# A two-layer decoder kernel: the first layer as an unrolled pipeline over batches, with the key and value stores on GpSimd's DMA queue

**Profile.** The page is one execution under the profiler, slowest core; times in us unless marked ns, Lnnn a source line. Parts: engine busy times, 40 slices in busy tenths (PEclk is TensorE's granted clock), DMA queues, the critical chain, the costliest instruction groups (busy, mean ns, idle before and its releaser), DMA issues.

```text
span 527.2 us, 11653 instructions
## 1 busy us (share of the span) xinstructions
PE 406.7 (77%) x4580; PEld 246.8 (47%) x4580; DVE 325.9 (62%) x678; ACT 259.3 (49%) x392; POOL 79.3 (15%) x151
## 2 busy tenths in 40 slices
PE   1889988453533999989898998885887995389997
PEld 0456656432310255555555555553443442247775
DVE  3465264434463889998899999841598884722211
ACT  1156265130200377877887877884245664033331
POOL 3332133402100000000000010000352410200000
PEclk9999999865555599999999999998788999579999
DMA  7905963751005504554444455300000000002221
GB/s 265 341 10 172 342 223 124 294 123 50 0 16 138 137 22 105 111 108 117 99 94 126 121 115 104 81 2 1 0 2 1 1 0 0 0 22 73 67 63 38
DMA packets 29967, 48.89 MB, mean 93 GB/s; under 512 B 6248, under 2 KB 19616, under 8 KB 27616
## 3 DMA queue, kind: packets, MB, share of 16 engines
q1 hardware_dynamic: 21808, 33.44, 24.8%
q10 hardware_dynamic: 8016, 14.75, 7.4%
q0 software_dynamic: 96, 0.05, 0.0%
HBM read 36.12 MB, written 12.11 MB: 91 GB/s over the span
## 4 chain that ended last, share of the span: by engine, by line
PE 37%; DVE 30%; ACT 10%; issue 5%; SPq 1%; POOL 1%; DMA 1%; ACTq 0%; POOLq 0%; DVEq 0%
DVE tC L996 18%; PE ps L1448 6%; PE ps L1457 5%; ACT arena L981 4%; PE ps L911 4%; PE ps L869 3%; PE ps L1108 2%; ACT arena L1207 2%; DVE xhN L185 1%; PE ps L895 1%; PE ps L199 1%; PE ps L1118 1%; PE ps L303 1%; PE ps L1109 1%; ACT arena L967 1%
## 5 line engine op out<-in xcount | busy, mean ns | idle before, releaser
L996 DVE TENSOR_REDUCE tC<-ps 128x1 f32<-128x512 f32 x256 | 158.8, 683 | 25.4 <-PE ps L869 25.2
L981 ACT ACTIVATE arena<-ps 128x1024 f32<-128x1024 f32 x128 | 129.1, 1023 | 28.3 <-PE ps L895 24.4
L911 PE MATMUL ps<-arena 128*9 128x128 f32 x2048 | 80.8, 276 | 9.8 <-ACT arena L981 8.9
L869 PE MATMUL ps<-arena 64*128 64x512 bf16 x256 | 67.0, 412 | 8.8 <-DMA arena<-q_stack 8.0
L911 PEld LDWEIGHTS ps<-arena 128*9 128x9 f32 x2048 | 43.4, 90 | 26.9 <-ACT arena L981 16.1
L895 PE MATMUL ps<-arena 64*128 64x128 bf16 x1024 | 55.5, 220 | 0.0
L895 PEld LDWEIGHTS ps<-arena 64*128 64x128 bf16 x1024 | 40.5, 95 | 12.5 <-issue 2.3
L869 PEld LDWEIGHTS ps<-arena 64*128 64x128 bf16 x256 | 18.1, 94 | 47.8 <-issue 27.3
L1504 ACT ACTIVATE arena<-ps,EC 128x512 f32<-128x512 f32 x32 | 22.0, 688 | 34.0 <-PE ps L1448 34.0
L199 PE MATMUL ps<-K,xhN 128*128 128x128 f32 x24 | 7.1, 450 | 39.4 <-DVE xhN L185 39.4
L1546 DVE SCALAR_TENSOR_TENSOR xN<-ps,small,xN 128x128 f32<-128x128 f32 x32 | 9.0, 344 | 41.0 <-PE ps L1457 41.0
(11 more groups left out here) (249 smaller groups left out, 580.1 us busy)
## 6 DMA issues: line engine op xcount, KB each, us to landing
k_parts_d<-arena ACTq DMA_DIRECT2D x4, 1536.0 KB, 7.7
arena<-k_parts_d SPq DMA_DIRECT2D x32, 192.0 KB
v_units<-arena ACTq DMA_DIRECT2D x4, 1152.0 KB, 7.5
arena<-v_units SPq DMA_DIRECT2D x16, 288.0 KB
arena<-in_ctx_t SPq DMA_DIRECT2D x4, 1024.0 KB, 6.6
arena<-in_ctx SPq DMA_DIRECT2D x8, 512.0 KB, 10.2
arena<-k_parts_d SPq DMA_DIRECT2D x32, 128.0 KB
arena<-in_w SPq DMA_DIRECT2D x16, 256.0 KB, 2.9
```

What stands on the lines that cost most here:

```text
L869: pe.matmul(bank(ring_bank("chunk", c)), q_of(n, 0)[rows, g_, :], k_slot[u][rows, g_, k_ * BANK:(k_ + 1) * BANK], start=True, stop=True).t ...
L911: m = pe.matmul(ps[32 * h_:32 * h_ + PV_COLS, 6 * BANK:6 * BANK + 128], v_slot[u][:, kt * HQ * PV_COLS + h_ * PV_COLS:kt * HQ * PV_COLS + ...
L981: act.activation(p_ring[k2 % 4], ps[:, 2 * BANK * (k2 % 2):2 * BANK * (k2 % 2) + 2 * BANK], ACT.Exp).then_inc(sem("exp1"), 1)
L996: v.tensor_reduce(chunk_max[n % 2][:, at:at + 1], bank(ring_bank("chunk", c)), AX.X, ALU.max, negate=True).then_inc(sem("max_taken"), 1)
```

**Timings so far.**

- time, median of 3 runs (lowest to highest): 531.71 us (531.05 to 532.0)
- profiled execution: its time, its span: 529.03 us, 527.2 us
- busy in the span: TensorE, VectorE, ScalarE, GpSimd: 77%, 62%, 49%, 15%
- chain that ended last, share: TensorE, VectorE, ScalarE: 37%, 30%, 10%

**Task.**

```python
# L0_xattn: one head, width 128, 2048 keys
logits = (q @ kernel_q + bias_q) @ (ctx @ kernel_k + bias_k).T / sqrt(128) + mask
out = softmax(logits) @ (ctx @ kernel_v + bias_v)
# L0_attn: weights normalized; per batch a softmax over the 8x8 head features, through the positions
q, k, v = (query @ normalized(w).T for w in (w_q, w_k, w_v))     # q, k also normalized per head
attn = softmax(einsum('bnsh,bnsk->bnhk', q, k / sqrt(S)), axis=3)
out = (0.5 * query + 0.5 * einsum('bnhk,bnsk->bnsh', attn, v) @ normalized(w_o).T) / sqrt(0.5)
# L0_ffn: each position mixed with the one before it
xr, xk = (mu * x + (1 - mu) * x_prev for mu in (mu_r, mu_k))
out = sigmoid(xr @ W_r.T) * (square(relu(xk @ W_k.T)) @ W_v.T)
# L1_xattn: 16 heads of width 8, the same 2048 keys
q, k, v = query @ Wq + bq, ctx @ Wk + bk, ctx @ Wv + bv
out = (softmax(q @ k.T / sqrt(8) + mask * -1e9) @ v) @ Wo + bo
x = x + L0_xattn(layernorm(x)); x = x + L0_attn(layernorm(x)); x = x + L0_ffn(layernorm(x))
x = x + L1_xattn(layernorm(x)); x = x + L1_attn(layernorm(x)); x = x + L1_ffn(layernorm(x))
```

**Modification.** The first layer no longer loops. Its four batches are written out as four rounds; in round i, TensorE, ScalarE, VectorE and GpSimd each get, in a fixed order, the first cross attention of batch i, the scores and the key and value projections of batch i+1, the self-attention of batch i-1, and the feed-forward and the second layer's queries of batch i-2. What these two last ones leave over (self-attention of batch 3, feed-forward and queries of batches 2 and 3) stands between the 24 chunks that go ahead of the second cross attention. The helpers named a_, f_ and q_ hold the old instructions of the self-attention, feed-forward and query projection, for one batch (128 columns instead of 512). Layernorms go by batch. The square root of the head norms goes from ScalarE to GpSimd as a power, the sigmoid becomes a tanh of the same argument halved, and two subtractions and sums of the softmax go into the exponential. The stores of keys and values move to GpSimd's queue; the constant rows of the key slots are loaded by DMA instead of being written by GpSimd. Key slots are loaded as soon as the batch buffers that they overlay are free. The second cross attention from its first step of the column loop on, and all that follows, is as before.

```diff
+            l0_load_turned(sp, 0)
+            sp.wait_ge(sem("in_mask0"), 16)
+            l0_load_natural(sp, 0)
+            l0_load_turned(sp, 1)
+            l0_load_natural(sp, 1)
+            l0_used(sp, 0)
+            l0_load_turned(sp, 2)
+            sp.wait_ge(sem("o0_done"), 1)
+            l0_load_natural(sp, 2)
+            l0_used(sp, 1)
+            l0_load_turned(sp, 3)
+            sp.wait_ge(sem("o0_done"), 2)
+            l0_load_natural(sp, 3)
+            l0_used(sp, 2)
+            sp.wait_ge(sem("mask1_out"), 48)
+            sp.wait_ge(sem("ones_out"), 16)
+            x1_load_ones(sp, 1)
+            x1_load_keys(sp, 0, 1)
+            sp.wait_ge(sem("o0_done"), 3)
+            x1_load_ones(sp, 0)
+            x1_load_keys(sp, 0, 0)
+            l0_used(sp, 3)
+            x1_load_ones(sp, 3)
+            x1_load_keys(sp, 0, 3)
+            x1_store_q(sp, 0)
+            sp.wait_ge(sem("q_zero"), 4)
+            sp.wait_ge(sem("q_ones"), 4)
+            x1_load_q(sp, 0)
+            sp.wait_ge(sem("o0_done"), 4)
+            x1_load_ones(sp, 2)
+            x1_load_keys(sp, 0, 2)
+            for i_ in range(2):
+                sp.wait_ge(sem(f"k_out{i_}"), 32)
+                sp.wait_ge(sem(f"v_out{i_}"), 32)
+            for u in range(UNITS):
+                x1_load_values(sp, 0, u)
+            for b in range(1, B):
+                x1_store_q(sp, b)
+            x1_load_q(sp, 1)
+        def l0_used(sp, b):
+            sp.wait_ge(sem("scores0"), 2 * b + 2)
+            sp.wait_ge(sem("k_proj"), 4 * b + 4)
+            sp.wait_ge(sem("v_proj"), 4 * b + 4)
...
+        def l0_store_keys(g, b):
+            g.wait_ge(sem("k1_done"), 4 * b + 4)
+            g.wait_ge(sem("k2_done"), 4 * b + 4)
+            g.wait_ge(sem("k3_done"), 4 * b + 4)
+            g.dma_start(k_parts_d[b, :, :, :].rearrange("j p n -> p j n"), k_parts[b % 2]
+                         ).then_inc(sem(f"k_out{b % 2}"), 16)
+            g.wait_ge(sem("v_added"), 4 * b + 4)
+            g.dma_start(v_units[b, :, :, :].rearrange("u k n -> k u n"),
+                         vbuf[b % 2].rearrange("p u t g e -> p u (t g e)")).then_inc(sem(f"v_out{b % 2}"), 16)
...
+            for i_ in range(B):
+                a_, f_ = i_ - 1, i_ - 2
+                turn_probs_pe(pe, i_, 0)
+                turn_probs_pe(pe, i_, 1)
+                turn_probs_pe(pe, i_, 2)
+                if f_ >= 0:
+                    f_turn_pe(pe, f_)
+                turn_probs_pe(pe, i_, 3)
+                if a_ >= 0:
+                    a_turn_pe(pe, a_)
+                if i_ + 1 < B:
+                    scores_pe(pe, i_ + 1, 0)
+                context_pe(pe, i_, 0)
+                if f_ >= 0:
+                    f_gates_pe(pe, f_)
+                if a_ >= 0:
+                    a_project_pe(pe, a_)
+                context_pe(pe, i_, 1)
+                context_pe(pe, i_, 2)
+                if f_ >= 0:
+                    f_value_pe(pe, f_)
+                context_pe(pe, i_, 3)
+                if i_ + 1 < B:
+                    scores_pe(pe, i_ + 1, 1)
+                    keys_pe(pe, i_ + 1, 0)
+                if a_ >= 0:
+                    a_scores_pe(pe, a_)
+                if i_ + 1 < B:
+                    keys_pe(pe, i_ + 1, 1)
+                if f_ >= 0:
+                    q_turn_pe(pe, f_)
+                if i_ + 1 < B:
+                    keys_pe(pe, i_ + 1, 2)
+                if a_ >= 0:
+                    a_mix_pe(pe, a_)
+                if f_ >= 0:
+                    q_project_pe(pe, f_)
+                if i_ + 1 < B:
+                    keys_pe(pe, i_ + 1, 3)
+                if a_ >= 0:
+                    a_out_pe(pe, a_)
+                out0_pe(pe, i_)
...
+        def ln_sums_dve(v, ln, b):
+            v.bn_stats(stats[:, b, :], xN[:, b, :]).then_inc(line(ln + "_stats"), 1)
+            v.wait_ge(*at(ln + "_stats", b))
+            v.bn_aggr(mv[:, b, :], stats[:, b, :]).then_inc(line(ln + "_mv"), 1)
+            v.wait_ge(*at(ln + "_mv", b))
+            v.tensor_scalar(var_eps[:, b:b + 1], mv[:, b, 1:2], 1e-5, None, ALU.add).then_inc(line(ln + "_ve"), 1)
+        def ln_root_pool(g, ln, b):
+            g.wait_ge(*at(ln + "_ve", b))
+            g.tensor_tensor(rstd[:, b:b + 1], var_eps[:, b:b + 1], neg_half[:, b:b + 1], ALU.pow
+                            ).then_inc(line(ln + "_rstd"), 1)
+        def ln_norm_dve(v, ln, b):
+            v.wait_ge(*at(ln + "_rstd", b))
+            v.tensor_scalar(xhN[:, b, :], xN[:, b, :], mv[:, b, 0:1], rstd[:, b:b + 1], ALU.subtract, ALU.mult
+                            ).then_inc(line(ln + "_xh"), 1)
...
+        def finish0_dve(v, b):
+            v.wait_ge(sem("exp0"), b + 1)
+            v.reciprocal(rinv[:, b:b + 1], rsum[:, b:b + 1]).then_inc(line("rinv0"), 1)
+            v.wait_ge(*at("rinv0", b))
+            v.wait_ge(sem("y0"), b + 1)
+            v.scalar_tensor_tensor(out=xN[:, b, :], in0=bank(7, 128, 128), scalar=rinv[:, b:b + 1],
+                                   in1=of(x_bv, b), op0=ALU.mult, op1=ALU.add).then_inc(line("x0_new"), 1)
+            v.wait_ge(*at("x0_new", b))
+            ln_sums_dve(v, "a_ln", b)
...
+            for i_ in range(B):
+                a_, f_ = i_ - 1, i_ - 2
+                if a_ >= 0:
+                    finish0_dve(v, a_)
+                if f_ >= 0:
+                    ln_norm_dve(v, "f_ln", f_)
+                if a_ >= 0:
+                    a_norm_dve(v, a_)
+                if f_ >= 0:
+                    f_mix_dve(v, f_)
+                if i_ + 1 < B:
+                    masked_dve(v, i_ + 1, 0)
+                if a_ >= 0:
+                    a_heads_dve(v, a_)
+                    a_scaled_dve(v, a_)
+                if f_ >= 0:
+                    f_out_dve(v, f_)
+                if i_ + 1 < B:
+                    masked_dve(v, i_ + 1, 1)
+                    shift_dve(v, i_ + 1)
+                if f_ >= 0:
+                    ln_norm_dve(v, "q_ln", f_)
+                if i_ + 1 < B:
+                    values_dve(v, i_ + 1, 0)
+                    key_rest_dve(v, i_ + 1, 0)
+                if a_ >= 0:
+                    a_shift_dve(v, a_)
+                if i_ + 1 < B:
+                    values_dve(v, i_ + 1, 1)
+                    key_rest_dve(v, i_ + 1, 1)
+                if a_ >= 0:
+                    a_probs_dve(v, a_)
+                if i_ + 1 < B:
+                    values_dve(v, i_ + 1, 2)
+                    key_rest_dve(v, i_ + 1, 2)
+                if f_ >= 0:
+                    q_parts_dve(v, f_)
+                if i_ + 1 < B:
+                    values_dve(v, i_ + 1, 3)
+                    key_rest_dve(v, i_ + 1, 3)
+                if a_ >= 0:
+                    a_out_dve(v, a_)
+            finish0_dve(v, B - 1)
...
+            for i_ in range(B):
+                a_, f_ = i_ - 1, i_ - 2
+                if a_ >= 0:
+                    ln_root_pool(g, "a_ln", a_)
+                if f_ >= 0:
+                    f_mix_pool(g, f_)
+                if a_ >= 0:
+                    a_root_pool(g, a_)
+                if f_ >= 0:
+                    ln_root_pool(g, "q_ln", f_)
+                    out_bias_pool(g, f_)
+                if i_ + 1 < B:
                     for c in range(4):
...
+                        key_third_pool(g, i_ + 1, c)
+                    l0_store_keys(g, i_ + 1)
+                if a_ >= 0:
+                    ln_root_pool(g, "f_ln", a_)
+            ln_root_pool(g, "a_ln", B - 1)
...
             for c in range(AHEAD):
+                if c == 2:
+                    pe.wait_ge(*at("x0_new", B - 1))
                 rows_chunk(pe, c)
                 if c == CHUNKS + 5:
                     turn_max_pe(pe, 0)
+                if c == 0:
+                    f_turn_pe(pe, 2)
+                if c == 2:
+                    a_turn_pe(pe, 3)
+                if c == 3:
+                    f_gates_pe(pe, 2)
+                if c == 4:
+                    a_project_pe(pe, 3)
+                if c == 6:
+                    f_value_pe(pe, 2)
+                if c == 8:
+                    a_scores_pe(pe, 3)
+                if c == 10:
+                    q_turn_pe(pe, 2)
+                if c == 11:
+                    a_mix_pe(pe, 3)
+                if c == 12:
+                    q_project_pe(pe, 2)
+                    a_out_pe(pe, 3)
+                if c == 15:
+                    f_turn_pe(pe, 3)
+                if c == 17:
+                    f_gates_pe(pe, 3)
+                if c == 19:
+                    f_value_pe(pe, 3)
+                if c == 22:
+                    q_turn_pe(pe, 3)
+                if c == 23:
+                    q_project_pe(pe, 3)
...
+            if N == 1:
+                pe.wait_ge(*at("x1_new", B - 1))
+                pe.wait_ge(*at("q_parts", B - 1, 1))
             after(pe, "exp1", N - 1)
...
-        def x1_init_pool(g, slots):
-            for i_ in slots:
```

(154 more changed lines are left out.)

731 lines of the change are left out of this document (362 added, 369 removed).

**Predicted.** Latency, not an engine, was taken to bound the kernel where the change acts; rounds ending at 118 us plus 32 us start the column loop near 150 instead of 180.5 us, saving 30.5 us: 501 us, range 486 to 516.

**Outcome.** Slower: a run takes 1.2% more time than it did.

The changed kernel takes 537.25 us (536.12 to 539.03, 4 runs) against 531.38 us before (four runs, one more than in the table above): a ratio of 1.0116, 95% interval 1.0094 to 1.0137, slower by 1.2%.

The account below looks back on a forecast made before the run.

Parts of the forecast that it names:

- latency bounds the stage and not an engine: Self-attention, feed-forward, layernorms and queries, 68.60 us: TensorE works 24.45 us, VectorE 30.86 us, each waiting for the other.
- The sum of the estimate: Rounds end at 118 us, then 32 us; column loop begins near 150 instead of 180.5 us, time falls 30.5 us.
- the length of each batch's chain of small steps: In the rounds: waits for each batch's chain, layernorm powers about 1 us on GpSimd, end them at 118 instead of 98.
- the stage left between them and the column loop: Behind the rounds: last batch's self-attention, feed-forward, query split, some 25 us, stretched by 13.56 us of maxima to 32 us.
- the work moved into the rounds at full clock: Some 60% of the self-attention and feed-forward work goes into the rounds: about 8 us TensorE, 18 us VectorE.
- The other side that was named: Large stores hold GpSimd 10 us or more each, some 17 us per round; about 560 us; slower given 0.05.

**Why the prediction was wrong.**

The forecast was 501 us, faster by 30 us; measured were 537.25 us against 531.38 us before.

**Main cause.** The change puts three GpSimd steps on the serial chain of small steps that each batch goes through, and what these three cost is larger than what the pipeline wins. With all three taken off the chain (root on ScalarE, stores on ScalarE's queue, weights' root ahead of the first store) the same pipeline ran in 503.09 us, 34.2 us less and 28.4 us below the kernel before of the same session (531.45 us). The cost is the waits, and behind the long ones a slower TensorE: its granted clock in the four rounds was 0.76, 0.94, 0.84 and 0.73, and 1.00, 1.00, 0.93 and 0.76 with the steps off the chain; by TensorE's busy time (77.2 against 70.5 us) some 7 us of the gain are clock, an estimate. One by one:

- The square root of the head norms, 128 x 32 values as a power on GpSimd, takes 5460 ns in each of four batches, and VectorE stood still 21.1 us for it. With a product in its place (251 ns; the norms are then wrong) the kernel took 521.43 us; with the root put back on ScalarE, table loads included, 522.60 us. By the medians this is the largest part, 14.65 us, if by little (the stores gave 13.4 us), and undoing it alone turns a kernel 1.2% slower than the one before into one 1.7% faster.
- The stores of keys and values stand on GpSimd's queue ahead of the layernorm power that the next round waits for: 0.58 us of waiting and two issues of 0.8 us each. With the stores put back on ScalarE's queue the kernel took 523.86 us; with the stores left on GpSimd but behind the powers, 528.65 us. In the second round that order made TensorE wait 3.29 instead of 0.99 us, and the four products behind the wait took 3.38 instead of 1.89 us.
- The root of the weights' norms stands behind the first store too, and TensorE idled 9.4 us for the normalized weights ahead of the first round. With that root moved ahead, the idle time was 2.8 us and every round ended 5.7 to 5.8 us earlier; the kernel's four runs took 522.29 to 532.15 us.

**What was right.** The forecast said that latency bounds the stage and not an engine, and in the changed kernel TensorE is busy for at most 75% of any round. (With the three steps off the chain it is busy for 84 to 87% of the first three, so there this hardly holds any more.) The column loop was left as it was (179.95 us against 180.31 us). The sum of the estimate, read without these three steps, comes near, in part by luck: estimated were rounds that end at 118 us, 32 us behind them and a column loop from 150 us; the kernel with the three steps off the chain shows 114.65, 38.57 and 153.22 us, so two errors of 3.4 and 6.6 us partly cancel.

**The step that failed.** It is the length of each batch's chain of small steps, from which the forecast took the end of the rounds, 118 us, and the stage left between them and the column loop, 32 us. They were 144 us and 43 us. The only GpSimd step counted in that chain was the layernorm's power, "about 1 us". The diff has another power, for the head norms, with 32 columns instead of 4, which the forecast put at nothing; a power grows by about 158 ns a column (545 ns for 1, 1010 ns for 4, 5460 ns for 32). The second half of the failure is that GpSimd's order counted for nothing in the sum: splitting the keys, powers and stores stood there as load on a little-used engine (15% busy before, 21% after), and who stands behind whom came in only as the risk that is told next. The weights' root ahead of the first round was not named at all. By the traces the rounds end 10.8 us earlier without the head power (the sum over the second to fourth rounds), 9.2 us earlier with the powers ahead of the stores and 5.7 us earlier with the weights' root moved: 25.7 of the 26 us. The forecast also reckoned the work moved into the rounds at full clock; they were granted 0.73 to 0.94, and what that cost is part of these figures. Of the 11 us in the stage behind the rounds the head power explains 4.5; the other 6.6 us were there in the kernel without the three steps too. An engine that is idle nearly four fifths of the time can still hold the chain.

**The other side that was named.** The forecast did say that stores might hold GpSimd and the powers behind it, at 10 us or more each, growing with the rows. That the powers wait behind the stores was right, the price was not: an issue took 0.83 us for 1.5 MB and 0.79 us for 1.1 MB, against 0.62 us for 16 KB in the kernel before, so it hardly grows. The cost is that the power stands behind it, and not that the store is long: with the stores left on the same queue behind the powers, the second and third rounds were 3.8 and 4.7 us shorter.

**A cost that hardly showed.** On ScalarE the root needs two table loads per batch. The Trainium skill, "ScalarE: Activation LUTs", section "What ACT_TABLE_LOAD costs", gives about 1283 ns for a load and a drain of about 1380 ns more. The trace of the kernel with the root on ScalarE agrees on the load (1283 ns, eight times), and shows no drain beside the loads for the root: in the second round the activations stand 0.02 us from the load on both sides. The root with all eight loads cost about 1.2 us more than no root at all (522.60 against 521.43 us), which is within the runs' scatter.

**What stays open.** The stage between the rounds and the column loop takes 38.6 us even without the three steps; TensorE runs there at a granted clock of 0.50, the lower of its two levels. How much of it is the chain of the last batch and how much the maxima between its steps was not measured. Nor was the cause of the 2.5 us behind the column loop tried: that part took 167.9 to 169.4 us in every trace of the pipeline, against 166.43 us before, with unchanged instructions. There is only one trace of the kernel before, of a run 2.4 us below its median, so this difference may be none of the change's.

**What to carry to other kernels.**

When work is cut into per-batch pieces and pipelined, list every step of the chain that is left per piece, and price each by its own shape on the engine that now does it; a price from another shape of the same operation holds only if two shapes show how it grows. Then write down, for each engine's queue, what stands directly ahead of each link of the chain: a store of 2.2 us on a nearly idle engine cost 3.8 and 4.7 us in two rounds here, because TensorE's clock fell behind the waits it caused. If a pipelined kernel comes out slower, look for the waits released by the least busy engine, and move these one at a time before giving up the pipeline.

**What the runs showed that was not expected.**

A power on GpSimd of 128 x 32 float32 values took 5460 ns where the product of the same two tiles took 251 ns, 22 times as long. A square root of the same tile on ScalarE took 229 ns behind a load of 1283 ns, so even with the second load, which the exponential behind it then needs, the table switch for one small tile took 2.8 us, about half of the power's time; behind that second load ScalarE still waited for VectorE in all four batches.
